# Cross-attention on eight cores: other heads' queries through DMAs, and three instead of four groups of 32-row matmuls per step

### Which function is being tuned?

```python
text_ehs, ip_ehs = ctx[:, :-4], ctx[:, -4:]
q, k_t, v_t = heads(x @ W_q), heads(text_ehs @ W_k), heads(text_ehs @ W_v)
probs_t = softmax(einsum('bhsd,bhtd->bhst', q, k_t) * 8 ** -0.5)
text_out = einsum('bhst,bhtd->bhsd', probs_t, v_t)
attn = einsum('bhsd,bhnd->bhsn', q, heads(ip_ehs @ W_k_ip)) * 8 ** -0.5
qsem = l2norm(einsum('bhst,bte->bhse', probs_t, text_ehs))
sem = einsum('bhse,bne->bhsn', qsem, l2norm(ip_ehs))
probs_ip = softmax(attn + 0.5 * sem) * spatial_mask
out = (text_out + einsum('bhsn,bhnd->bhsd', probs_ip, v_ip)) @ W_out + b_out + x
```

### What was edited?

The queries of heads 4 to 19 were computed with weights that GpSimd had spread to 32 rows a head, as eight f32 products of 128 columns at the end of the prologue. Now two products give them once, for 128 plain channels, behind the first quad's queries; ScalarE and VectorE make the high and low f16 parts, and twelve DMAs copy them into the stacked rows, which GpSimd has set to zero. In the first two steps the places are set anew, and one residual unit of step 1 goes from GpSimd to VectorE. From the third step on the maxima are taken in chunks of 512, 512, 65 and 512 columns; the short one stands with the second, in an unused part of a value bank, and the third and fourth score units share a place. So a step has three groups of 32-row matmuls.

```diff
+    WIDE = 512
+    WIDE_CUT = [slice(0, WIDE), slice(WIDE, 2 * WIDE), slice(3 * WIDE, T), slice(2 * WIDE, 3 * WIDE)]
+    SHORT = 2
...
-        wq_stack = sb("wq_stack", [CG, MG, QUADS * P], F32)
+        wq_stack = sb("wq_stack", [CG, MG, P], F32)
+        q_part = [sb(f"q_{part}", [P, S], F16) for part in ("hi", "lo")]
...
-        PE_ORDER = stages_of("""norms, k0 0, k1 0, k0 1, q 0, k0 2, m 0 0, m 0 1, k0 3, k1 1, m 0 2, m 0 3, v 0, turn 0, s 0, s 1, k1 2,
-            v 1, k1 3, v 2, s 2, v 3, s 3, v 4, q 1""")
+        PE_ORDER = stages_of("""norms, k0 0, k1 0, k0 1, q 0, q 1, k0 2, m 0 0, m 0 1, k0 3, k1 1, m 0 2, m 0 3, v 0, turn 0, s 0, s 1, k1 2,
+            v 1, k1 3, v 2, s 2, v 3, s 3, v 4""")
-        DVE_ORDER: ... rows 1, k1 2, lo 0 0, v 1, k1 3, rows 2, v 2, lo 0 2, v 3, v 4, lo 0 3, m 1 0, q 1, m 1 1, ...
+        DVE_ORDER: ... rows 1, k1 2, lo 0 0, v 1, k1 3, v 2, rows 2, lo 0 2, v 3, v 4, lo 0 3, m 1 0, m 1 1, ...
...
-            return sc_ps[0] if m < 2 and c % 2 == 1 else max_ps
-        MAX_AFTER = {(1, 0): ("v", 4)}
+            return sc_ps[0] if m < 2 and c % 2 != m else max_ps
+        def wide(m):
+            return m >= 4
+        short_max = val_ps[1][:, 384:512].rearrange("p (a c) -> p a c", a=2)
+        MAX_AFTER = {(1, 1): ("v", 4)}
...
         def lo_on_pool(m, u):
-            return u == 1 or (m, u) == (1, 2)
+            return u == 1
...
+            def wide_maximum(n, places, turn):
+                first, second, third = places
+                work.extend([(first, 1, "max", n, 0), (second, 1, "max", n, 1), (second, 3, "short", n), (third, 1, "max", n, 3),
+                             (third, 2, "parts", n), (turn, 0, "turn", n), (turn, 1, "rows", n)])
             if m == 0:
-                maximum(1, (0, 2, 4, 6), 10)
-                score(1, (12, 15, 18, 21), (18, 0, None, None))
-                maximum(2, (12, 15, 18, 21), None)
+                maximum(1, (0, 3, 5, 7), 13)
+                score(1, (14, 17, 20, 24), (17, 0, None, None))
+                maximum(2, (14, 17, 20, 24), None)
             elif m == 1:
-                work.extend([(4, 0, "turn", 2), (4, 1, "rows", 2), (2, 0, "lo", 1, 3)])
-                score(2, (5, 10, 15, 19), (12, 0, 24, None))
-                maximum(3, (5, 10, 15, 19), 24)
+                work.extend([(5, 0, "turn", 2), (5, 1, "rows", 2), (5, 4, "lo", 1, 2), (6, 4, "lo", 1, 3)])
+                score(2, (7, 11, 15, 19), (14, 0, 25, None))
+                maximum(3, (7, 11, 15, 19), 25)
             elif m + 1 < PAIRS:
-                score(m + 1, (1, 6, 11, 16), (7, 0, 20, 24))
+                score(m + 1, (1, 6, 14, 14), (7, 0, 20, 22))
                 if m + 2 < PAIRS:
-                    maximum(m + 2, (1, 6, 11, 16), 23)
+                    wide_maximum(m + 2, (1, 6, 14), 20)
...
+            for quad in range(1, QUADS):
+                for r, part in ((0, q_part[0]), (1, q_part[0]), (2, q_part[1])):
+                    stack_rows(q_stack, quad, r, part)
...
+            nc.gpsimd.memset(q_stack[:, 1:QUADS, :], 0.0).then_inc(q_zero, 1)
-            def rest():      # spread the weights of quads 1 to 4 on GpSimd
...
             def q(i):        # on ScalarE
+                if i == 0:
+                    return nc.scalar.activation(q_stack[:, 0, :], BANKS["q", 0][:, 0:S], ACT.Identity,
+                                                scale=col_sb[:, Q_SIGN])
+                return nc.scalar.activation(q_part[0][:], BANKS["q", 1], ACT.Copy, scale=Q_SCALE)
...
-                first = 3
+                first = 2 if m > 1 else 3     # the score unit before which ScalarE reads the first head's values
...
+                if wide(m) and c == 1:
+                    pe.wait_ge(val_read[1], m - 2)
+                    short_chunk(m, 0).then_inc(short_half, 1)
...
+            def short_done(m):
+                pe.wait_ge(short_half, sum(wide(i) for i in range(m + 1)))
+                short_chunk(m, 1).then_inc(max_scores, 1)
...
                 if s == 0:
+                    if a == 1 and m + 2 < PAIRS and wide(m + 2):
+                        pe.wait_ge(max_free, (NCH + 1) * (m + 2) + SHORT + 1)
```

More of the change, by code:

```diff
@@ L62, in xattn @@
     NCH = len(K_CUT)
-    assert len(M_CUT) == NCH and all(m.stop <= k.stop for m, k in zip(M_CUT, K_CUT))
+    WIDE = 512
+    WIDE_CUT = [slice(0, WIDE), slice(WIDE, 2 * WIDE), slice(3 * WIDE, T), slice(2 * WIDE, 3 * WIDE)]
+    SHORT = 2
+    assert len(M_CUT) == len(WIDE_CUT) == NCH and all(m.stop <= k.stop for m, k in zip(M_CUT, K_CUT))
+    assert 0 < T - 3 * WIDE <= 64
     UNITS = (NT + 3) // 4
@@ L173, in xattn @@
         wk_done, wq_done = sem("wk_done"), sem("wq_done")
+        q_zero = sem("q_zero")
         const_rows = sem("const_rows")
@@ L184, in xattn @@
         val_read = [sem(f"val_read{a}") for a in range(2)]
+        short_half = sem("short_half")
         ip_pe, ip_dve = sem("ip_pe"), sem("ip_dve")
@@ L199, in stages_of @@
             return [tuple(int(w) if w.isdigit() else w for w in stage.split()) for stage in text.split(",")]
-        PE_ORDER = stages_of("""norms, k0 0, k1 0, k0 1, q 0, k0 2, m 0 0, m 0 1, k0 3, k1 1, m 0 2, m 0 3, v 0, turn 0, s 0, s 1, k1 2,
-            v 1, k1 3, v 2, s 2, v 3, s 3, v 4, q 1""")
[L203 to L207, removed]
+        PE_ORDER = stages_of("""norms, k0 0, k1 0, k0 1, q 0, q 1, k0 2, m 0 0, m 0 1, k0 3, k1 1, m 0 2, m 0 3, v 0, turn 0, s 0, s 1, k1 2,
+            v 1, k1 3, v 2, s 2, v 3, s 3, v 4""")
+        ACT_ORDER = stages_of("""k0 0, k1 0, k0 1, q 0, q 1, k0 2, k0 3, rows 0, rows 1, k1 1, v 0, s 0, k1 2, s 1, v 1, k1 3, rows 2, v 2, s 2,
+            v 3, s 3, v 4, read 0""")
+        DVE_ORDER = stages_of("""norms, k0 0, k1 0, weights, k0 1, q 0, q 1, k0 2, m 0 0, m 0 1, k0 3, m 0 2, m 0 3, parts 0, k1 1, turned 0, v 0,
+            rows 1, k1 2, lo 0 0, v 1, k1 3, v 2, rows 2, lo 0 2, v 3, v 4, lo 0 3, m 1 0, m 1 1, m 1 2, m 1 3, parts 1, turned 1""")
+        POOL_ORDER = stages_of("""power, const 1, const 2, unit, identity, scale 0, rows 0, const 3, const 4, lo 1, first 0, first 1,
             values 1""")
@@ L217, in xattn @@
             for order in (PE_ORDER, ACT_ORDER, DVE_ORDER, POOL_ORDER))
-        BANKS = {("norms",): val_ps[1][:, 512 - IP:512], ("q", 0): sc_ps[0][:, 0, :], ("q", 1): val_ps[1]}
+        BANKS = {("norms",): val_ps[1][:, 512 - IP:512], ("q", 0): sc_ps[0][:, 0, :], ("q", 1): val_ps[1][:, 0:P]}
         BANKS.update({("k0", c): sc_ps[1][:, c % 2, :] for c in range(NCH)})
@@ L224, in xattn, with max_cut @@
                       ("v", 4): max_ps[:, 1, :]})
-        BANK_BEFORE = {("k0", 2): ("k0", 0), ("k0", 3): ("k0", 1), ("v", 0): ("k1", 0), ("k1", 1): ("norms",),
-                       ("v", 2): ("v", 0), ("k1", 2): ("k1", 1), ("v", 4): ("v", 1), ("k1", 3): ("k1", 2), ("q", 1): ("k1", 3)}
-        VALUES_AFTER = [("v", 2), ("q", 1)]
+        BANK_BEFORE = {("k0", 2): ("k0", 0), ("k0", 3): ("k0", 1), ("v", 0): ("k1", 0), ("q", 1): ("norms",), ("k1", 1): ("q", 1),
+                       ("v", 2): ("v", 0), ("k1", 2): ("k1", 1), ("v", 4): ("v", 1), ("k1", 3): ("k1", 2)}
+        VALUES_AFTER = [("v", 2), ("k1", NCH - 1)]
         def max_banks(m, c):
-            return sc_ps[0] if m < 2 and c % 2 == 1 else max_ps
-        MAX_AFTER = {(1, 0): ("v", 4)}
+            return sc_ps[0] if m < 2 and c % 2 != m else max_ps
+        def wide(m):
+            return m >= 4
+        def max_cut(m, c):
+            return WIDE_CUT[c] if wide(m) else M_CUT[c]
+        short_max = val_ps[1][:, 384:512].rearrange("p (a c) -> p a c", a=2)
+        MAX_AFTER = {(1, 1): ("v", 4)}
         V_PER = 3
@@ L253, in row_pieces @@
             return [(P, s)] if s.stop < NT else [(P, slice(s.start, NT - 1)), (STACK, slice(NT - 1, NT))]
-        Q_QUADS = [slice(0, 1), slice(1, QUADS)]
+        FIRST_QUAD = slice(0, 1)
+        REST = slice(QUAD * DH, C)
         K_SIGN, K_LO, K_CONST, Q_SIGN, Q_LO, V_TAIL = (slice(i, i + 1) for i in range(6))
@@ L392, in _, with stack_rows @@
                 sp.dma_start(c_rows[at:at + TAIL, NT - 1, :], ctx[T_TAIL:T, :]).then_inc(rows_in[2], 16)
-            def stack_rows(quad, r, part):
+            def stack_rows(stack, quad, r, part):
                 own = slice((quad - 1) * QUAD * DH, quad * QUAD * DH)
-                sp.dma_start(k_stack[r:P:KINDS, quad, 0:TK], part[own, :]).then_inc(quad_in[quad], 16)
+                sp.dma_start(stack[r:P:KINDS, quad, 0:part.shape[1]], part[own, :]).then_inc(quad_in[quad], 16)
+            sp.wait_ge(pro_act, ACT_AT["q", 1])
+            sp.wait_ge(pro_dve, DVE_AT["q", 1])
+            sp.wait_ge(q_zero, 1)
+            for quad in range(1, QUADS):
+                for r, part in ((0, q_part[0]), (1, q_part[0]), (2, q_part[1])):
+                    stack_rows(q_stack, quad, r, part)
             sp.wait_ge(pro_act, ACT_AT["k1", NCH - 1])
@@ L403, in _ @@
                 for r, part in ((0, k_part[0]), (1, k_part[1]), (2, k_part[0])):
```

(56 more changed lines are left out.)

### What did one profiled run look like?

How to read it: one execution, slowest core, us unless ns; L and a number is a source line. 1 busy time by engine, 2 the same in 40 slices (tenths; PEclk the granted TensorE clock), 3 DMA queues, 4 the chain that set the end, 5 groups by cost and what they waited for, 6 DMA issues and landing times.

```text
span 149.8 us, 3198 instructions; the slowest of 8 cores (147.6 to 149.8 us)
## 1 busy us (share of the span) xinstructions
PE 142.1 (95%) x1293; PEld 107.2 (72%) x1293; DVE 94.0 (63%) x175; ACT 88.3 (59%) x178; POOL 53.6 (36%) x63
## 2 busy tenths in 40 slices
PE   7599979999899999999999999999999999999992
PEld 7494457795576677777777787777777788788761
DVE  0114796698779478966864884776776655253752
ACT  3014559971197596875856948939938854920240
POOL 4515993542009561061151330520610610518110
PEclk9959999999999999999999999999999999999999
DMA  4899600066500000000000000000000000000000
GB/s 84 179 255 288 228 24 7 10 169 173 147 4 2 4 2 0 4 0 0 4 0 0 0 4 0 0 4 0 0 4 0 2 4 0 0 4 0 0 2 22
DMA packets 4845, 6.12 MB, mean 41 GB/s; under 512 B 835, under 2 KB 4238, under 8 KB 4830
## 3 DMA queue, kind: packets, MB, share of 16 engines
q1 hardware_dynamic: 4302, 5.47, 13.6%
q10 hardware_dynamic: 528, 0.44, 1.2%
HBM read 4.55 MB, written 0.08 MB: 31 GB/s over the span
## 4 chain that ended last, share of the span: by engine, by line
PE 78%; DVE 9%; DMA 4%; ACT 4%; POOL 2%; issue 1%; SPq 0%; DVEq 0%
PE val_ps L993 21%; PE val_ps L994 18%; PE val_ps L996 16%; DVE mx L709 5%; DMA cT_raw<-in_ctxT 4%; PE sc_ps L963 4%; PE max_ps L942 4%; PE val_ps L865 3%; PE max_ps L885 3%; POOL p_lo L296 2%; PE sc_ps L865 2%; ACT p L563 1%; PE val_ps L853 1%; PE val_ps L885 1%; ACT p_hi L565 1%
## 5 line engine op out<-in xcount | busy, mean ns | idle before, releaser
L993 PE MATMUL val_ps<-aug,p_hi 128*128 128x269 f16 (+1 forms) x260 | 71.9, 280 | 0.1
L994 PE MATMUL val_ps<-aug,p_hi 128*128 128x269 f16 (+1 forms) x260 | 71.4, 278 | 0.0
L996 PE MATMUL val_ps<-aug,p_lo 128*128 128x269 f16 x240 | 66.7, 278 | 0.0
L709 DVE TENSOR_REDUCE mx<-max_ps 128x2 f32<-128x800 f32 (+1 forms) x36 | 35.6, 990 | 21.1 <-PE max_ps L942 21.1
L563 ACT ACTIVATE p<-sc_ps 128x1024 f32<-128x1024 f32 (+1 forms) x40 | 34.9, 872 | 12.0 <-PE sc_ps L963 11.9
L565 ACT ACTIVATE p_hi<-sc_ps 128x1024 f16<-128x1024 f32 (+1 forms) x40 | 34.9, 872 | 0.0
L302 POOL COPY aug<-v_parts 128x208 f16<-128x208 f16 (+2 forms) x21 | 9.2, 440 | 65.3 <-PE val_ps L994 65.3
L993 PEld LDWEIGHTS val_ps<-aug,p_hi 128*128 128x128 f16 (+1 forms) x260 | 25.4, 98 | 8.9 <-issue 0.7
L994 PEld LDWEIGHTS val_ps<-aug,p_hi 128*128 128x128 f16 (+1 forms) x260 | 25.5, 98 | 3.6
L296 POOL TENSOR_TENSOR p_lo<-p,p_hi 128x1024 f16<-128x1024 f32 x11 | 24.6, 2242 | 7.9 <-ACT p_hi L565 7.9
L996 PEld LDWEIGHTS val_ps<-aug,p_lo 128*128 128x128 f16 x240 | 23.4, 98 | 4.2
(11 more groups left out here) (131 smaller groups left out, 133.1 us busy)
## 6 DMA issues: line engine op xcount, KB each, us to landing
c_rows<-in_ctx SPq DMA_DIRECT2D x3, 512.0 KB, 11.1
cT_raw<-in_ctxT SPq DMA_DIRECT2D x2, 416.0 KB, 8.5
k_stack<-k_hi SPq DMA_DIRECT2D x8, 103.8 KB, 2.4
cT_raw<-in_ctxT SPq DMA_DIRECT2D x2, 208.0 KB, 4.9
k_stack<-k_lo SPq DMA_DIRECT2D x4, 103.8 KB, 2.5
image_sb<-in_image SPq DMA_DIRECT2D x1, 400.5 KB, 3.6
cT_raw<-in_ctxT SPq DMA_DIRECT2D x1, 349.0 KB, 9.2
values_sb<-in_values SPq DMA_DIRECT2D x1, 228.0 KB, 10.0
```

The lines of the kernel that those rows point to most:

```text
L709: nc.vector.tensor_reduce(mx[:, :, c], max_banks(m, c)[:, :, 0:n], AX.X, ALU.max).then_inc(max_free, 1)
L993: nc.tensor.matmul(acc, hi, x_hi, start=(s == 0), stop=False)
L994: last = nc.tensor.matmul(acc, hi, x_lo, start=False, stop=(s == NT - 1))
L996: nc.tensor.matmul(acc, p_lo[:, par, a, s, :], x_hi, start=False, stop=False)
```

### What were the times without the change?

| what | before |
|---|---|
| time, median of 3 runs (range) | 151.56 us (151.56 to 151.93) |
| the profiled execution: its time | 151.6 us |
| the same: span of its slowest core | 149.8 us |
| PE busy | 142.1 us (95%) |
| weight loads busy | 107.2 us (72%) |
| DVE busy | 94.0 us (63%) |
| ACT busy | 88.3 us (59%) |
| POOL busy | 53.6 us (36%) |
| the chain that ended last, on PE | 78% |
| the same, on DVE / DMA / ACT / POOL | 9% / 4% / 4% / 2% |
| spans of the eight cores | 147.6 to 149.8 us |

### What was expected?

The prediction took TensorE as the bound, busy 95% of the span and carrying 78% of the chain of waits. Its terms, 1.3 + 0.7 + 1.9 = 3.9 us saved, gave 147.7 us, between 146.7 and 149.3.

### What happened to the run time?

Change in run time: -1.6%.

The changed kernel takes 149.0 us (median of 4 runs, 148.9 to 150.06) against 151.57 us (4 runs, 151.56 to 151.93): the ratio is 0.984, with a 95% interval of 0.982 to 0.987. That is 2.6 us less, where 3.9 us were forecast.

What follows compares the result with a forecast made beforehand.

Steps and rivals of the forecast that it cites:

- 1.9 us: Steps from the third on: three groups instead of four save 0.28 us in six steps and 0.25 us in the ninth.
- 1.3 us net: Prologue: 1.95 us of old queries leave TensorE, 0.45 us returns early; with VectorE's swapped order, 1.3 us net.
- the new order of VectorE's work in the prologue: Prologue: the swapped order lets the first value columns be ready sooner; counted within the 1.3 us net.
- the six of the prediction: Prologue: six small transfers, claimed to run far ahead of their use; no size given.
- 0.7 us for the first two steps: First two steps: later second turn and one residual moved from GpSimd to VectorE, together estimated to save 0.7 us.
- the wait in front of the second turn: First two steps: placing the turn three slots later should remove most of the 0.54 us wait for the maxima.
- one residual from GpSimd: Step 1: GpSimd's two residuals, 5.46 us, lose one to VectorE, which should free the value matmuls behind it.
- The strongest way to a slower kernel: Seven steps: TensorE waits 0.6 us each for longer reductions, prologue gain lost, 152.2 us; chance of slower 0.04.

### Why was the prediction right in direction and too large?

**What made the kernel faster.** The main cause is the group of 32-row matmuls that is gone from the steps from the third on: 1.7 us of the 2.7 us by which the slowest core's span fell. With the four groups of before put back alone, steps 3 to 7 (counted from 0) took 10.50 us again instead of 10.24, and the kernel 150.5 us. With only the last two score matmuls moved to a slot of their own, the chunks of the maxima as wide as in the changed kernel, they took 10.48 us and the kernel 150.3 us. So the price is that of a group. The prediction sized it from one group's start times and forecast 1.9 us: 0.28 us in each of six steps and 0.25 us in the ninth. Part of that is a slip: it took four groups for 1.67 us, where its own 0.43 us for three of them and 0.36 us for the fourth make 1.65, and the saving 0.26 us. Measured were 0.26 us in five steps and 0.25 us in the ninth, but only 0.09 us in the third. There VectorE first works off a residual left from the step before, and its first reduction comes late; this is read from the trace, and with the first two steps' old places the third step took 10.27 instead of 10.41 us, so the missing 0.14 us is a cost of the new places.

The weight loads show the switch: in the changed kernel that of a group starts at 68.15 us, 0.32 us after the one ahead of it, where two in a row are 0.12 us apart. The Trainium skill, TensorEngine Tiling (Array Packing), Key Properties, says that "Mode switching requires drain"; this gap fits it, though the trace does not show what fills the gap. Two short score matmuls in a group of their own cost 0.29 us. The trace also shows that maximum and score matmuls, in different row groups, start within 0.01 us of each other (68.15 and 68.16 us), as the Trainium skill, TensorE: Matmul & The Clock Gate, The mechanism (of Part 3), describes tiles that overlap.

**The prologue: the right mechanism, slightly too large.** The prediction had 1.3 us net: the old queries' 1.95 us off the end, 0.45 us back on the early chain. The traces show 1.50 us off and 0.44 us back, 1.06 us. The early cost was hit; the other side was 0.2 us smaller. The prediction also counted on the new order of VectorE's work in the prologue, and no run shows a gain from it. With the old queries and the new order the first value matmul came 12.30 us after the first turn, as before the change. VectorE was through with its prologue work 12.9 us after the first turn, in the changed kernel and with the old queries put back, and 12.5 us after it in the kernel before; whether the old order beside the new queries would give these 0.4 us back was not tried. The transfers are twelve, not the six of the prediction, and TensorE never waits for them.

**The step that failed: 0.7 us for the first two steps.** The prediction added this to the prologue's gain. Steps 0 and 1 took 23.86 us before and 23.85 us after. Two things were wrong in it.

First, it treated the start of the value matmuls and the wait in front of the second turn as two independent gains. Both meet in VectorE's list. Relative to the first turn, the value matmuls start 1.5 us earlier, but VectorE starts its maxima for the second turn only 0.2 us earlier (12.9 us after the first turn; 13.1 before, and there only after 0.63 us of idle time until TensorE had the first chunk). The second turn comes 0.96 us earlier (17.36 against 18.32 us): 0.2 us by that start, most of the rest because VectorE no longer makes the other queries' low part (0.75 us) between two maxima. The 0.54 us in front of the turn did go, as forecast, but two waits for banks came in its place. One, of 0.3 us, is due to VectorE's late start, and gives back part of the prologue's gain. The other, of 0.3 us at the end of step 0, stands there with the old queries too: the new places put a residual on VectorE ahead of the reduction that frees the bank.

The two parts of the change need each other. With the old places, banks and residual kept and the new queries in, TensorE stood 1.22 us for a bank that VectorE still read, and step 0 took 13.6 us: prologue and first two steps together were only 0.05 us shorter than before the change. With the old queries and the new places, steps 0 and 1 took 23.5 us instead of 23.9, of which the third step gave back 0.14 us. With both, step 0 is 0.32 us longer than with the new places alone (12.72 against 12.40 us), by the first of these waits. So the new places gain 0.9 us beside the new queries and 0.2 us without them; the new queries, which looked like 1.06 us by the prologue, gain 0.75 us beside the new places and next to nothing without them.

Second, the prediction took one residual from GpSimd to be a wait removed. The two residuals on GpSimd had cost TensorE 0.26 and 0.08 us. The wait moved and grew to 0.55 us: on VectorE the residual stood behind the third turn, for which VectorE stood idle for 0.87 us, and the value matmul that needs the residual started late. With nothing changed but that residual put ahead of the turn, step 1 fell from 11.13 to 10.71 us on all eight cores. So this part of the forecast gain was there and was lost by the order on VectorE.

**The other side.** The strongest way to a slower kernel was that the reductions over 1024 columns (forecast 1.25 us, measured 1.23) with a turn only six slots behind them would stop TensorE. No wait for them shows in the steps from the fourth on, and TensorE is busy all of their 10.24 us. The 152.2 us given for this case does not come out of its terms: 0.6 us in each of seven steps and the loss of the prologue's 1.3 us on top of 147.7 us make 153.2 us. The measured 149.0 us lies inside the range of 146.7 to 149.3 us, near its upper end.

### What carries over to other kernels?

Where small-row matmuls stand between full-row ones, count the groups, not the matmuls: here a group of two short matmuls cost 0.29 us, and joined to another it cost 0.05 us. To join groups, use the rows that a group leaves idle, and make the pieces just wide enough to need one group fewer.

Gains on one engine in neighbouring stages are not added before asking which list feeds both. Measure from a common landmark how much earlier the second engine becomes ready; that limits how much of the first engine's gain survives.

When work is moved to another engine because its old one was late, look at what stands ahead of it there: behind a turn it cost 0.55 us, more than the 0.34 us before, and ahead of it 0.4 us came free.

### What did the runs show of the hardware?

- The busy share hides a switch: TensorE reads as busy for 10.24 of 10.24 us and for 10.50 of 10.50 us, since a value matmul's record outlasts the start of the next by 0.16 us. Only the distance of starts shows the 0.26 us.
- From step 1 on the stages agree within 0.02 us on the eight cores of a kernel, and the steps that an edit leaves alone agree over six kernels. Single cores differ before that (one step 0 of 12.88 us, one prologue stage of 14.59 us), and the first queries start anywhere from 10.6 to 13.1 us after the span's start in the changed kernel. So stage lengths settled questions of 0.3 us that the times, with intervals of 0.5% and more, left open.
- A residual of 1024 columns took GpSimd 3.2 us in step 1 before, where VectorE worked on one of its own for part of it, and 2.12 us in the changed kernel, where VectorE's came earlier and it ran beside reductions only. The cause was not tested. The two residuals together took 5.5 us on all eight cores, in the kernel before and again in the changed kernel with the old places.
